# A hexagonal convolution block on one core: the wrap copies moved from GpSimd to VectorE

## The chip, the cores and the metric

The kernel runs on one core of a Trainium2 chip. The metric is the time on the device in microseconds, from the start to the end of one execution; less is better.

## What is computed

The input x is fp32 with 2048 images of 64 channels and 16 x 16 pixels. Each image is normalised by group (32 groups of 2 channels), three convolutions of stride 2 with masked 4 x 4 kernels of 5 taps each are applied, their results are interleaved into one 16 x 16 image, and this is added to x. Ahead of the convolutions 30 pixels on the border of the padded image are overwritten with 30 other pixels of the same image (the grid is a hexagonal one that wraps around). This overwriting is what the change is about.

```python
xp = jnp.pad(x, ((0, 0), (0, 0), (1, 1), (1, 1)))
xp = xp.at[:, :, DST_R, DST_C].set(xp[:, :, SRC_R, SRC_C])
up = _conv(xp, w_up * jnp.asarray(_UP), b_up)
left = _conv(xp, w_left * jnp.asarray(_LEFT), b_left)
right = _conv(xp, w_right * jnp.asarray(_RIGHT), b_right)
out = jnp.zeros((B, O, 16, 16), x.dtype)
out = out.at[:, :, 0::2, 0::2].set(up)
out = out.at[:, :, 1::2, 0::2].set(left)
out = out.at[:, :, 1::2, 1::2].set(right)
...
x = x + _L0_conv_ref(_gn(x), ...)
```

## The kernel before

The batch is cut into 64 chunks of 32 images. A chunk is a tile of 128 partitions (two images' 64 channels) by 16 pairs of images by 256 pixels, 2 MB, in one of 8 slots of `xs`. All semaphores are written by hand, and each engine runs its own program in order. For one chunk k:

- SP loads chunk k into its slot (L167), and later stores the slot (L173), in which the result has been added. After store(k) it waits for the store before it and issues the load of chunk k+7.
- DVE takes statistics of two images at a time, `bn` (BATCH_NORM_STATS2, L222, 8 per chunk). `moments(k)` (L230 to L243) swaps neighbouring channels' statistics with a stream shuffle and ends in `var`. `norms(k)` (L251 to L265) turns ACT's square root into `rstd` and `nmr`. `normalise(k)` (L270) writes the first 8 pairs, normalised, into the padded image `tn` (two buffers, k % 2) and increments `t_dve` (for chunk 0 DVE takes 9 pairs and ACT 7). Between the small operations of moments(k) and norms(k) stand the statistics of chunk k+1, which fill the waits for one's own results: one behind the shuffle, one behind the operation ahead of var, two behind var, then one each behind the reciprocal and the three operations that follow it.
- ACT waits for var and takes the square root, `root(k)` (L303). Then it evacuates the four PSUM banks of chunk k-2 into `res` with the bias, `evacuate` (L338, 10 instructions), and then normalises pairs 8 to 15 of chunk k into `tn`, `normalise` (L309, 8 instructions), and increments `t_act`. `normalise` on both engines also waits until PE has finished chunk k-2.
- POOL waits for `t_dve` and `t_act` and copies the border pixels inside `tn`: `wrap(k)` (L404), five copies of 128, 128, 128, 64 and 32 elements per partition. It then increments `t_ready`. Ahead of wrap(k) it adds the four banks of chunk k-2 to the slot of `xs`, `add` (L393, 12 instructions); the last add of a bank lets ACT overwrite `res`, and that of the fourth lets SP store.
- PE waits for `t_ready` and convolves, `convolve` (L449, about 244 matmuls, with a small one at L461 that takes up the waits), into one of two sets of four banks. The last chunk is convolved, evacuated, added and stored in two halves.

So wrap(k) on POOL stands between both normalisations of chunk k and PE. On DVE, moments(k+1) follow normalise(k) with no wait for ACT.

Of the kernel before, what the change touches and what calls it, by code (L numbers as in the profile page):

```python
# [15 lines left out]
G = 16  # L16
NCHUNK = B // (2 * G)
SLOTS = 8
LAG = 2
# [7 lines left out]
T_PAIR = 17 * TP  # L27
# [28 lines left out]
NB = len(BANKS)  # L56
# [23 lines left out]
def view(tensor, at, dims, first=0, parts=P):  # L80

    full = tensor[:, ]
    row = full.ap[0][0]
    return bass.AP(full.tensor, full.offset + first * row + at, [[row, parts]] + [list(d) for d in dims])


def hex_conv(nc, x, w_up, b_up, w_left, b_left, w_right, b_right, out):
    ctx = ExitStack()
    with ctx:
# [10 lines left out]
        tn = [sb(f"tn{b}", [P, G * T_PAIR], F32) for b in range(2)]  # L100
# [32 lines left out]
        bn_done = sem("bn_done")  # L133
# [4 lines left out]
        t_dve = sem("t_dve")  # L138
        t_act = sem("t_act")
# [71 lines left out]
        @block.vector  # L211
        def _(dve):
            def bn(k, u0, u1):

                if k >= NCHUNK:
                    return
                s = k % SLOTS
                if u0 == 0 and k:
                    dve.wait_ge(loaded[s], 16 * (k // SLOTS + 1))
                for u in range(u0, u1):  # L220
                    both = view(xs, (s * G + 2 * u) * PIX, [(1, PIX), (PIX, 2)])
                    last = nc.vector.bn_stats(stats[:, k % 2, 2 * u:2 * u + 2].rearrange("p g a -> p (g a)"), both)  # L222
                if u1 == G // 2:
                    last.then_inc(bn_done, 1)

            def moments(k, ahead):

                done = STAT_OPS * k
                own = stats[:, k % 2]
                nc.vector.stream_shuffle(mate[:].rearrange("p g a -> p (g a)"), own.rearrange("p g a -> p (g a)"),  # L230
                                         [p ^ 1 for p in range(32)]).then_inc(stat_step, 1)
                bn(ahead, 0, 1)
                dve.wait_ge(stat_step, done + 1)
                nc.vector.tensor_tensor(gap[:], own[:, :, 1], mate[:, :, 1], ALU.subtract).then_inc(stat_step, 1)  # L234
                nc.vector.tensor_tensor(m2[:], own[:, :, 2], mate[:, :, 2], ALU.add).then_inc(stat_step, 1)  # L235
                nc.vector.tensor_tensor(msum[:], own[:, :, 1], mate[:, :, 1], ALU.add).then_inc(stat_step, 1)  # L236
                dve.wait_ge(stat_step, done + 2)
                nc.vector.scalar_tensor_tensor(gap2[:], gap[:], float(PIX // 2), gap[:],  # L238
                                               op0=ALU.mult, op1=ALU.mult).then_inc(stat_step, 1)
                bn(ahead, 1, 2)  # L240
                dve.wait_ge(stat_step, done + 5)

                nc.vector.scalar_tensor_tensor(var[:], gap2[:], EPS * GROUP, m2[:],  # L243
                                               op0=ALU.add, op1=ALU.add).then_inc(var_ready, 1)
                bn(ahead, 2, 4)

            def norms(k, ahead):

                done = STAT_OPS * k + 5
                dve.wait_ge(std_ready, k + 1)  # L250
                nc.vector.reciprocal(small[:, 0], std[:]).then_inc(stat_step, 1)  # L251
                bn(ahead, 4, 5)
                dve.wait_ge(stat_step, done + 1)
                nc.vector.scalar_tensor_tensor(small[:, 1], var[:], -0.5 / GROUP, small[:, 0],  # L254
                                               op0=ALU.mult, op1=ALU.mult).then_inc(stat_step, 1)
                bn(ahead, 5, 6)
                dve.wait_ge(stat_step, done + 2)
                nc.vector.tensor_tensor(small[:, 2], small[:, 1], small[:, 0], ALU.mult).then_inc(stat_step, 1)  # L258
                bn(ahead, 6, 7)
                dve.wait_ge(stat_step, done + 3)  # L260
                nc.vector.scalar_tensor_tensor(rstd[:], small[:, 2], 1.5, small[:, 0],  # L261
                                               op0=ALU.add, op1=ALU.mult).then_inc(stat_step, 1)
                bn(ahead, 7, 8)
                dve.wait_ge(stat_step, done + 4)
                nc.vector.scalar_tensor_tensor(nmr[:], msum[:], -0.5, rstd[:],  # L265
                                               op0=ALU.mult, op1=ALU.mult).then_inc(norm_ready, 1)

            def t_pairs(b, s, g0, g1):
                for g in range(g0, g1):
                    last = nc.vector.tensor_scalar(t_image(b, g), x_image(s, g), rstd[:, g:g + 1], nmr[:, g:g + 1],  # L270
                                                   ALU.mult, ALU.add)
                return last

            def normalise(k, pairs=GD):
                dve.wait_ge(norm_ready, k + 1)
                wait_t_free(dve, k)
                t_pairs(k % 2, k % SLOTS, 0, pairs).then_inc(t_dve, 1)

            for n in range(4):
                if n < 3:  # L280
                    dve.wait_ge(quarter[n], 16)
                else:
                    dve.wait_ge(loaded[0], 16)
                bn(0, QUARTER // 2 * n, QUARTER // 2 * (n + 1))
            dve.wait_ge(bn_done, 1)
            moments(0, NCHUNK)
            norms(0, NCHUNK)
            normalise(0, GD0)
            bn(1, 0, G // 2)
            dve.wait_ge(bn_done, 2)  # L290

            for k in range(1, NCHUNK):
                moments(k, k + 1)
                norms(k, k + 1)
                normalise(k)
                if k + 1 < NCHUNK:
                    dve.wait_ge(bn_done, k + 2)

        @block.scalar
        def _(act):  # L300
# [69 lines left out]
        @block.gpsimd  # L370
        def _(pool):
            nc.gpsimd.memset(blank[:].bitcast(F32), 0.0)
            nc.gpsimd.memset(ident[:], 0.0).then_inc(cleared, 1)
            for at in (0, (NTAP + 1) * C):
                nc.gpsimd.memset(used[:, at:at + C], 0.0)
            for t in tn:

                nc.gpsimd.memset(view(t, t_at(1, 17), [(T_PAIR, G), (TP, HW), (1, 2)]), 0.0)
                nc.gpsimd.memset(view(t, t_at(1, 0), [(T_PAIR, G), (1, 1)]), 0.0)
                nc.gpsimd.memset(view(t, t_at(17, 1), [(T_PAIR, G), (1, TP - 1)]), 0.0)  # L380
            pool.wait_ge(cleared, 1)
            nc.gpsimd.affine_select(out=ident[:], in_=ident[:], compare_op=ALU.not_equal, fill=1.0,
                                    base=0, pattern=[[-1, C]], channel_multiplier=1).then_inc(cleared, 1)

            def add(k, s, j, g0=0, pairs=G):

                pool.wait_ge(bank_empty, PREP_BANKS + NB * k + j + 1)
                at = BANK_AT[j]
                for t, r0, c0, rows, dr, dc, w in BANKS[j]:
                    x0 = (s * G + g0) * PIX + HW * (2 * r0 + OUT_AT[t][0]) + 2 * c0 + OUT_AT[t][1]  # L390
                    xstep = 2 * HW * dr + 2 * dc
                    onto = view(xs, x0, [(PIX, pairs), (xstep, rows), (2, w)])
                    last = nc.gpsimd.tensor_tensor(onto, view(res, at, [(rows * w, pairs), (w, rows), (1, w)]),  # L393
                                                   onto, ALU.add)
                    at += rows * w * pairs
                last.then_inc(bank_added, 1)

            def wrap(k):

                b = k % 2  # L400
                pool.wait_ge(t_dve, k + 1)
                pool.wait_ge(t_act, k + 1)
                for dst, src, dims in WRAPS:
                    last = nc.gpsimd.tensor_copy(view(tn[b], dst, [(T_PAIR, G)] + [(d, n) for d, _, n in dims]),  # L404
                                                 view(tn[b], src, [(T_PAIR, G)] + [(d, n) for _, d, n in dims]))
                last.then_inc(t_ready, 1)

            for k in range(NCHUNK):
                if k >= LAG:
                    for j in range(NB):  # L410
                        add(k - LAG, (k - LAG) % SLOTS, j)
                wrap(k)
            for j in range(NB):
                add(NCHUNK - LAG, (NCHUNK - LAG) % SLOTS, j)
            for half in range(2):
                for j in range(NB):
                    add(NCHUNK - 1 + half, SLOTS - 1, j, G // 2 * half, G // 2)
# [91 lines left out]
```

## Time and profile before

| | us |
|---|---|
| median of 3 runs | 757.45 (756.86 to 758.77) |
| the profiled execution | 756.86 |
| its span, first to last instruction | 755.1 |

Busy in the span: PE 704.7 us (93%), its weight loads 635.4 (84%), DVE 676.3 (90%), ACT 576.4 (76%), POOL 489.1 (65%). The 16 DMA engines move 269.7 MB, 357 GB/s over the span, and the granted clock of TensorE is 0.992 of full speed. Busy time says how much work an engine has. It doesn't say which wait ends last in a chunk; for that one reads the timeline of a single chunk, from the last piece of one normalisation to the next, and asks of each instruction what it was waiting for. The releaser in brackets behind an instruction names that.

### The profile page before, as it was taken

Reading aid. Unit: us, or ns where it says so; the run is one execution under the profiler, and the core shown is the slowest. Engines: PE = TensorE matmul, PEld = TensorE weight load, DVE = VectorE, ACT = ScalarE, POOL = GpSimd, SP = SyncE. Lnnn points to the kernel's source line nnn. Section 1 sums busy time; section 2 is a strip of 40 time slices with the busy share of each in tenths; the row PEclk is TensorE's granted clock in tenths of the full one; section 3 lists DMA queues with packets and bytes.
Section 4 is the critical chain, followed back from the end, with each engine's and each line's share of the span. In section 5 each row is a group of like instructions: output and inputs, shape, how many; then the busy total and the mean of one; then the engine's idle time right before and its main releaser. Section 6 shows DMA issues by size and latency. Waiting matters only on the chain.

```text
span 755.1 us, 36563 instructions
## 1 busy us (share of the span) xinstructions
PE 704.7 (93%) x15762; PEld 635.4 (84%) x15762; DVE 676.3 (90%) x1793; ACT 576.4 (76%) x1258; POOL 489.1 (65%) x1115
## 2 busy tenths in 40 slices
PE   0999999999999999999999999999999999999974
PEld 0888999899899989998988888898888888888864
DVE  5899999999999999989989999999999999999900
ACT  2687787778777877788787787787787787787853
POOL 1177667766776677667567567667667667667663
PEclk9999999999999999999999999999999999999996
DMA  9999999999999999999999999999999999999983
GB/s 261 328 360 378 377 382 377 368 359 369 364 367 380 366 364 365 364 357 369 363 361 370 369 375 371 366 377 366 375 372 364 378 369 372 362 379 372 357 288 121
DMA packets 265022, 269.68 MB, mean 357 GB/s; under 512 B 2640, under 2 KB 264784, under 8 KB 264976
## 3 DMA queue, kind: packets, MB, share of 16 engines
q1 hardware_dynamic: 264976, 269.23, 104.4%
q14 instruction: 37, 0.30, 0.1%
q8 instruction: 9, 0.15, 0.1%
HBM read 135.01 MB, written 134.22 MB: 357 GB/s over the span
## 4 chain that ended last, share of the span: by engine, by line
DMA 51%; PE 40%; ACT 2%; issue 2%; DVE 2%; POOL 1%; SPq 1%; POOLq 0%; ACTq 0%
PE bank L449 38%; DMA xs<-in_x 29%; DMA out<-xs 20%; DMA xs<-in_L_conv_w_right 2%; POOL xs L393 1%; ACT res L338 1%; DVE stats L222 1%; PE bank L428 1%; PE bank L461 1%; ACT tn L309 1%; SPq L173 0%; ACT xs L351 0%; SPq L177 0%; DVE m L235 0%; POOL tn L404 0%
## 5 line engine op out<-in xcount | busy, mean ns | idle before, releaser
L449 PE MATMUL bank<-tn,wts 64*64 64x192 f32 (+5 forms) x15600 | 690.3, 323 | 8.0 <-issue 8.0
L449 PEld LDWEIGHTS bank<-tn,wts 64*64 64x64 f32 x15600 | 616.1, 137 | 42.7 <-issue 8.1
L393 POOL TENSOR_TENSOR xs<-res,xs 128x192 f32<-128x192 f32 (+6 forms) x780 | 389.7, 537 | 80.1 <-ACT res L338 80.0
L222 DVE BATCH_NORM_STATS2 stats<-xs 128x6 f32<-128x512 f32 x512 | 346.9, 690 | 39.3 <-DMA xs<-in_x 39.3
L338 ACT ACTIVATE res<-bank,bias 64x512 f32<-64x512 f32 (+6 forms) x650 | 304.1, 468 | 73.1 <-PE bank L449 64.0
L309 ACT ACTIVATE tn<-xs,nmr,rstd 128x256 f32<-128x256 f32 x511 | 258.9, 592 | 5.4 <-DVE nmr L265 3.8
L404 POOL COPY tn<-tn 128x128 f32<-128x128 f32 (+2 forms) x320 | 97.9, 361 | 180.3 <-ACT tn L309 180.3
L270 DVE TENSOR_SCALAR tn<-xs,rstd,nmr 128x256 f32<-128x256 f32 x513 | 207.4, 474 | 2.3
L303 ACT ACTIVATE std<-var 128x16 f32<-128x16 f32 x64 | 13.4, 210 | 90.2 <-DVE var L243 90.2
L461 PEld LDWEIGHTS bank<-blank 128*128 128x128 f16 x130 | 12.5, 96 | 49.1 <-issue 42.0
L461 PE MATMUL bank<-blank 128*128 128x2 f16 x130 | 23.0, 177 | 15.3 <-POOL tn L404 14.4
L261 DVE SCALAR_TENSOR_TENSOR rstd<-small 128x16 f32<-128x16 f32 x64 | 31.9, 498 | 0.1
L265 DVE SCALAR_TENSOR_TENSOR nmr<-msum,rstd 128x16 f32<-128x16 f32 x64 | 26.2, 410 | 0.1
L428 PE MATMUL bank<-ident,xs 64*128 64x64 f32 x32 | 7.1, 419 | 18.6 <-ACT xs L351 18.6
L254 DVE SCALAR_TENSOR_TENSOR small<-var,small 128x16 f32<-128x16 f32 x64 | 24.4, 381 | 0.1
L258 DVE TENSOR_TENSOR small<-small 128x16 f32<-128x16 f32 x64 | 22.7, 355 | 0.1
L428 PEld LDWEIGHTS bank<-ident,xs 64*128 64x128 f32 x32 | 6.9, 329 | 18.6 <-ACT xs L351 18.6
L235 DVE TENSOR_TENSOR m<-stats,mate 128x16 f32<-128x16 f32 x64 | 19.0, 297 | 0.0
L236 DVE TENSOR_TENSOR msum<-stats,mate 128x16 f32<-128x16 f32 x64 | 17.6, 275 | 0.0
L251 DVE RECIPROCAL small<-std 128x16 f32<-128x16 f32 x64 | 14.9, 233 | 0.7 <-ACT std L303 0.7
L238 DVE SCALAR_TENSOR_TENSOR gap<-gap 128x16 f32<-128x16 f32 x64 | 14.5, 226 | 0.0
L234 DVE TENSOR_TENSOR gap<-stats,mate 128x16 f32<-128x16 f32 x64 | 13.0, 203 | 0.1
(18 smaller groups left out, 35.8 us busy)
## 6 DMA issues: line engine op xcount, KB each, us to landing
xs<-in_x SPq DMA_DIRECT2D x63, 2048.0 KB, 16.9
out<-xs SPq DMA_DIRECT2D x63, 2048.0 KB, 17.1
xs<-in_x SPq DMA_DIRECT2D x4, 512.0 KB, 5.7
out<-xs SPq DMA_DIRECT2D x2, 1024.0 KB, 5.3
xs<-in_L_conv_w_up SPq DMA_DIRECT2D x1, 256.0 KB, 8.3
xs<-in_L_conv_w_left SPq DMA_DIRECT2D x1, 256.0 KB, 9.0
xs<-in_L_conv_w_right SPq DMA_DIRECT2D x1, 256.0 KB, 11.3
bias<-in_L_conv_b_up SPq DMA_DIRECT2D x2, 0.2 KB, 7.5
```

What stands on the lines that cost most here:

```text
L222: last = nc.vector.bn_stats(stats[:, k % 2, 2 * u:2 * u + 2].rearrange("p g a -> p (g a)"), both)
L254: nc.vector.scalar_tensor_tensor(small[:, 1], var[:], -0.5 / GROUP, small[:, 0], op0=ALU.mult, op1=ALU.mult).then_inc(stat_step, 1)
L258: nc.vector.tensor_tensor(small[:, 2], small[:, 1], small[:, 0], ALU.mult).then_inc(stat_step, 1)
L261: nc.vector.scalar_tensor_tensor(rstd[:], small[:, 2], 1.5, small[:, 0], op0=ALU.add, op1=ALU.mult).then_inc(stat_step, 1)
L265: nc.vector.scalar_tensor_tensor(nmr[:], msum[:], -0.5, rstd[:], op0=ALU.mult, op1=ALU.mult).then_inc(norm_ready, 1)
L270: last = nc.vector.tensor_scalar(t_image(b, g), x_image(s, g), rstd[:, g:g + 1], nmr[:, g:g + 1], ALU.mult, ALU.add)
L309: last = nc.scalar.activation(t_image(k % 2, g), x_image(k % SLOTS, g), ACT.Identity, bias=nmr[:, g:g + 1], scale=rstd[:, g:g + 1])
L338: last = nc.scalar.activation(res[onto, BANK_AT[j] + at:BANK_AT[j] + at + cols], psum[NB * b + j][banks, at:at + cols], ACT.Identity, bias ...
L393: last = nc.gpsimd.tensor_tensor(onto, view(res, at, [(rows * w, pairs), (w, rows), (1, w)]), onto, ALU.add)
L404: last = nc.gpsimd.tensor_copy(view(tn[b], dst, [(T_PAIR, G)] + [(d, n) for d, _, n in dims]), view(tn[b], src, [(T_PAIR, G)] + [(d, n) fo ...
L449: last = nc.tensor.matmul(psum[bank + j][to:to + C, at:at + cols], wts[first:first + C, NT * rect[0] + n, :], taps(b, rect, tap, g0, pairs ...
L461: nc.tensor.matmul(psum[j][:, BANK_COLS[j % NB]:BANK_COLS[j % NB] + 2], blank[:], blank[:, 0:2], start=True, stop=True, skip_group_check=True)
```

## The change

The five copies of wrap(k) move from POOL to DVE, where they stand behind normalise(k). DVE waits for t_act of chunk k ahead of them. The statistics 6 and 7 of chunk k+1 leave norms(k) and stand between normalise(k) and wrap(k). The wait for bn_done of chunk k+1, which stood at the end of the loop's body, now stands ahead of the last copy. Chunk 0's wrap stands ahead of the statistics of chunk 1. POOL only adds. ACT, PE and SP keep their programs.

```diff
@@ norms(k, ahead), DVE
                 nc.vector.tensor_tensor(small[:, 2], small[:, 1], small[:, 0], ALU.mult).then_inc(stat_step, 1)
-                bn(ahead, 6, 7)
                 dve.wait_ge(stat_step, done + 3)
                 nc.vector.scalar_tensor_tensor(rstd[:], small[:, 2], 1.5, small[:, 0],
                                                op0=ALU.add, op1=ALU.mult).then_inc(stat_step, 1)
-                bn(ahead, 7, 8)
                 dve.wait_ge(stat_step, done + 4)
...
@@ DVE
+            def wrap(k, ahead):
+                b = k % 2
+                dve.wait_ge(t_dve, k + 1)
+                dve.wait_ge(t_act, k + 1)
+                for n, (dst, src, dims) in enumerate(WRAPS):
+                    if n == len(WRAPS) - 1 and ahead < NCHUNK:
+
+                        dve.wait_ge(bn_done, ahead + 1)
+                    last = nc.vector.tensor_copy(view(tn[b], dst, [(T_PAIR, G)] + [(d, n) for d, _, n in dims]),
+                                                 view(tn[b], src, [(T_PAIR, G)] + [(d, n) for _, d, n in dims]))
+                last.then_inc(t_ready, 1)
...
             normalise(0, GD0)
+            wrap(0, NCHUNK)
             bn(1, 0, G // 2)
...
                 normalise(k)
-                if k + 1 < NCHUNK:
-                    dve.wait_ge(bn_done, k + 2)
+                bn(k + 1, 6, G // 2)
+                wrap(k, k + 1)
...
@@ POOL
-            def wrap(k):
-
-                b = k % 2
-                pool.wait_ge(t_dve, k + 1)
-                pool.wait_ge(t_act, k + 1)
-                for dst, src, dims in WRAPS:
-                    last = nc.gpsimd.tensor_copy(view(tn[b], dst, [(T_PAIR, G)] + [(d, n) for d, _, n in dims]),
-                                                 view(tn[b], src, [(T_PAIR, G)] + [(d, n) for _, d, n in dims]))
-                last.then_inc(t_ready, 1)
-
-            for k in range(NCHUNK):
-                if k >= LAG:
-                    for j in range(NB):
-                        add(k - LAG, (k - LAG) % SLOTS, j)
-                wrap(k)
-            for j in range(NB):
-                add(NCHUNK - LAG, (NCHUNK - LAG) % SLOTS, j)
+            for k in range(NCHUNK - 1):
+                for j in range(NB):
+                    add(k, k % SLOTS, j)
```

DVE, before, from the end of the norms of one chunk to the var of the next, with the semaphores that each row waits for:

```order
L258 TENSOR_TENSOR small<-small 128x16 [waits stat_step]
L222 BN_STATS stats<-xs 128x6
L261 SCALAR_TENSOR_TENSOR rstd<-small 128x16 [waits stat_step]
L222 BN_STATS stats<-xs 128x6
L265 SCALAR_TENSOR_TENSOR nmr<-msum,rstd 128x16 [waits stat_step]
L270 TENSOR_SCALAR tn<-xs,rstd,nmr 128x16x16 [waits bank_full3,bank_full2,norm_ready]
L270 TENSOR_SCALAR tn<-xs,rstd,nmr 128x16x16 x7
L230 STREAM_SHUFFLE mate<-stats 128x48 [waits bn_done]
L222 BN_STATS stats<-xs 128x6 [waits loaded5]
```

The shuffle that opens the moments follows the eight normalisations and waits for nothing of ACT's. The same place now:

```order
L258 TENSOR_TENSOR small<-small 128x16 [waits stat_step]
L260 SCALAR_TENSOR_TENSOR rstd<-small 128x16 [waits stat_step]
L263 SCALAR_TENSOR_TENSOR nmr<-msum,rstd 128x16 [waits stat_step]
L268 TENSOR_SCALAR tn<-xs,rstd,nmr 128x16x16 [waits bank_full3,bank_full2,norm_ready]
L268 TENSOR_SCALAR tn<-xs,rstd,nmr 128x16x16 x7
L222 BN_STATS stats<-xs 128x6 x2
L285 COPY tn<-tn 128x16x2x4 [waits t_act,t_dve]
L285 COPY tn<-tn 128x16x2x4 x2
L285 COPY tn<-tn 128x16x2x2
L285 COPY tn<-tn 128x16x2 [waits bn_done]
L230 STREAM_SHUFFLE mate<-stats 128x48
L222 BN_STATS stats<-xs 128x6 [waits loaded4]
```

The two statistics have moved behind the normalisations, and five copies, the first of which waits for ACT's t_act, stand ahead of the shuffle. POOL, before, between the last adds of one chunk and the first of the next:

```order
L393 TENSOR_TENSOR xs<-res,xs 128x16x2x2
L404 COPY tn<-tn 128x16x2x4 [waits t_act,t_dve]
L404 COPY tn<-tn 128x16x2x4 x2
L404 COPY tn<-tn 128x16x2x2
L404 COPY tn<-tn 128x16x2
L393 TENSOR_TENSOR xs<-res,xs 128x16x3x6 [waits bank_empty]
```

And now:

```order
L405 TENSOR_TENSOR xs<-res,xs 128x16x2x2
L405 TENSOR_TENSOR xs<-res,xs 128x16x2x3
L405 TENSOR_TENSOR xs<-res,xs 128x16x2x2
L405 TENSOR_TENSOR xs<-res,xs 128x16x3x6 [waits bank_empty]
L405 TENSOR_TENSOR xs<-res,xs 128x16x2x6
```

The adds of one chunk follow those of the one before, with no wait for t_act or t_dve between them.

## Rows read from the trace of the kernel before

**Rows 1.** The page's part 4, the chain that ended last, by engine.

```profile
DMA 51%; PE 40%; ACT 2%; issue 2%; DVE 2%; POOL 1%; SPq 1%; POOLq 0%; ACTq 0%
```

**Rows 2.** Windows: stretch, busy us of PE, PEld, DVE, ACT, POOL, clock, DMA share, GB/s.

```profile
200.00:300.00 100.00, 100.00 (x2253) 90.19 (x2249) 99.63 (x259) 80.05 (x174) 71.17 (x159) 1.00 1.07 367
...
500.00:600.00 100.00, 96.26 (x2167) 86.80 (x2161) 92.87 (x247) 79.85 (x171) 67.28 (x150) 1.00 1.08 372
```

**Rows 3.** Waits of ACT and of DVE: us in total, times, the longest.

```profile
ACT std L303 <- DVE var L243: 90.2, 38, 10.1
...
DVE stats L222 <- DMA xs<-in_x: 39.3, 41, 4.4
```

**Rows 4.** Timeline, 508 to 520 us: start, duration, instruction [idle before, releaser].

```profile
508.33 0.59 ACT L309 ACTIVATE tn<-xs,nmr,rstd 128x256 f32<-128x256 f32 x1
...
508.76 0.71 DVE L222 BATCH_NORM_STATS2 stats<-xs 128x6 f32<-128x512 f32 x1 [0.76 <-DMA xs<-in_x]
509.05 1.53 POOL L404 COPY tn<-tn 128x128 f32<-128x128 f32 x5 [2.30 <-ACT tn L309]
...
510.71 0.17 PE L461 MATMUL bank<-blank 128*128 128x2 f16 x1 [0.43 <-POOL tn L404]
...
510.96 0.15 DVE L243 SCALAR_TENSOR_TENSOR var<-gap,m 128x16 f32<-128x16 f32 x1
...
511.15 0.22 ACT L303 ACTIVATE std<-var 128x16 f32<-128x16 f32 x1 [2.23 <-DVE var L243]
511.27 4.87 ACT L338 ACTIVATE res<-bank,bias 128x480 f32<-128x480 f32 x10
512.00 6.06 POOL L393 TENSOR_TENSOR xs<-res,xs 128x288 f32<-128x288 f32 x12 [1.41 <-ACT res L338]
...
515.68 0.38 DVE L265 SCALAR_TENSOR_TENSOR nmr<-msum,rstd 128x16 f32<-128x16 f32 x1
516.09 3.07 DVE L270 TENSOR_SCALAR tn<-xs,rstd,nmr 128x256 f32<-128x256 f32 x8
516.17 4.06 ACT L309 ACTIVATE tn<-xs,nmr,rstd 128x256 f32<-128x256 f32 x8
```

**Rows 5.** Timeline of DVE, 206 to 208 us.

```profile
206.35 0.20 DVE L230 STREAM_SHUFFLE mate<-stats 128x48 f32<-128x48 f32 x1
...
207.07 0.16 DVE L234 TENSOR_TENSOR gap<-stats,mate 128x16 f32<-128x16 f32 x1
207.16 0.17 DVE L235 TENSOR_TENSOR m<-stats,mate 128x16 f32<-128x16 f32 x1
...
208.04 0.16 DVE L243 SCALAR_TENSOR_TENSOR var<-gap,m 128x16 f32<-128x16 f32 x1
```

**Rows 6.** Timeline of the start, 14 to 33 us.

```profile
14.63 0.18 DVE L261 SCALAR_TENSOR_TENSOR rstd<-small 128x16 f32<-128x16 f32 x1
14.84 0.17 DVE L265 SCALAR_TENSOR_TENSOR nmr<-msum,rstd 128x16 f32<-128x16 f32 x1
15.05 2.99 DVE L270 TENSOR_SCALAR tn<-xs,rstd,nmr 128x256 f32<-128x256 f32 x9
...
18.45 3.56 ACT L309 ACTIVATE tn<-xs,nmr,rstd 128x256 f32<-128x256 f32 x7
...
21.21 4.92 DVE L222 BATCH_NORM_STATS2 stats<-xs 128x6 f32<-128x512 f32 x8 [3.17 <-DMA xs<-in_x]
...
27.10 0.70 DVE L222 BATCH_NORM_STATS2 stats<-xs 128x6 f32<-128x512 f32 x1 [0.72 <-DMA xs<-in_x]
...
32.93 4.06 ACT L309 ACTIVATE tn<-xs,nmr,rstd 128x256 f32<-128x256 f32 x8 [3.85 <-DVE nmr L265]
```

**Rows 7.** Timeline of the end, 714 to 726 us.

```profile
714.21 4.98 DVE L270 TENSOR_SCALAR tn<-xs,rstd,nmr 128x256 f32<-128x256 f32 x8
...
721.75 1.54 POOL L404 COPY tn<-tn 128x128 f32<-128x128 f32 x5 [1.28 <-ACT tn L309]
...
725.15 0.18 PE L461 MATMUL bank<-blank 128*128 128x2 f16 x1
```

## The prediction

> **What bounds the kernel now.** I read the windows first, then the chain, then one chunk in the timeline of each half of the run. The chain of what ended last is DMA for 51% and PE for 40% [rows 1]: that is two regimes one after the other, and the windows show where they part. From 200 to 300 us PE is busy for all of 100 us, and DVE for 99.6; from 500 to 600 us PE is down to 96.3 and DVE to 92.9, with the DMA share above 1 in both [rows 2]. In the first regime PE sets the step of one chunk; in the second the loads and stores do. There DVE waits for a load in nearly every chunk: 39.3 us over 41 waits [rows 3]. The step is then 11.31 us: ACT's last normalisation of a chunk ends at 508.33 + 0.59 = 508.92, that of the next at 516.17 + 4.06 = 520.23 [rows 4]. Over the whole kernel the mean follows from the first and the last of these ends: chunk 1 at 32.93 + 4.06 = 36.99 [rows 6], chunk 63 about 0.12 us before POOL's wrap of it starts, 721.75 - 0.12 = 721.63 [rows 7], 62 steps, so **11.04 us** each. The share of the engines doesn't decide the case. What decides is which work in one chunk stands in a row, and that is in the timeline.
>
> ACT works in order on each chunk: root, evacuations of the chunk two before, normalisation of pairs 8 to 15. It is busy 9 of 11.3 us and idles before the root, waiting for DVE's var: 90.2 us over 38 waits [rows 3], 2.23 us in the chunk shown [rows 4]. Today that wait is set by the load (bn waits 0.76 us for it at 508.76) and by nothing that ACT did before: DVE starts the moments of a chunk without asking for t_act. POOL alone asks for t_act, and its wraps, 1.53 us at 509.05, delay only PE, by 0.43 us at 510.71 [rows 4].
>
> **The change, part by part.**
>
> *The closed loop.* The wrap now stands on DVE between normalise(k) and moments(k+1), and waits for t_act of chunk k. Behind it in DVE's order are the shuffle, the first statistics, and var of chunk k+1. ACT's root of k+1 waits for that var, and behind the root stand the evacuations of k-1 and the normalisation of k+1, whose end releases the next wrap. So a ring closes that was open before. No buffer and no earlier load can loosen it, since every member is of one chunk or the next. Its length, each term from a row:
>
> 1. ACT's end to the waiting engine's start: 508.92 to 509.05 for POOL today, 0.12 us; I take the same for DVE [rows 4].
> 2. The five copies: W, below.
> 3. Shuffle to the end of var, with POOL at rest: 206.35 to 208.04 + 0.16, 1.85 us [rows 5].
> 4. Var's end at 511.11 to the start of the evacuations at 511.27, the root between them: 0.16 us.
> 5. The evacuations to the start of the normalisation: 511.27 to 516.17, 4.90 us.
> 6. The normalisation: 4.06 us. Terms 4 to 6 are read in [rows 4].
>
> Without W that is 0.12 + 1.85 + 0.16 + 4.90 + 4.06 = **11.09 us**, already above today's mean step of 11.04. Whatever W is comes on top.
>
> *W.* The trace has no DVE copy of these tiles. Its DVE instructions in a row, start to start, POOL at rest: 16 elements 0.09 us (207.07 to 207.16) [rows 5]; 256 elements, nine in 2.99, (2.99 - 0.08)/9 = 0.323; 512 elements, eight in 4.92, 0.61 [rows 6], and I use 0.62. The price grows with the elements. Between 16 and 256 it is 0.00097 us an element: 128 elements 0.20, 64 elements 0.14, 32 elements 0.11. Three of the first and one of each of the others: **W = 0.84 us**. Bounds: half the elements per copy, by the same line (0.14, 0.14, 0.14, 0.11, 0.09), 0.61 us; as slow as on POOL, 1.53 us [rows 4]. I take 0.84, as strided reads cost nothing extra where the trace has them: the statistics read two images 256 elements apart in turn and still cost 0.62 for 512.
>
> The Trainium skill, VectorE: DVE Perf Modes, section Mode 2×_2P, says that a single-source copy from SBUF to SBUF whose outermost dimension is even handles two fp32 elements a cycle through both ports. The copies have 16 pairs outermost, so by it W would be nearer to 0.6; the TENSOR_SCALAR of 256 elements would fall under the same rule and doesn't look like it, at 0.323 against 0.62 for twice the elements [rows 6]. What it would give is the second case below.
>
> The copies will find POOL at rest. Its adds start 0.73 us after the evacuations and last 6.06 (512.00) [rows 4], so they end 6.8 us after that start, and ACT ends 8.96 after it.
>
> *The two statistics moved behind normalise.* They cost 2 × 0.62 = 1.24 us and cover ACT's normalisation, so they are hidden as long as DVE is done when ACT is. In norms each stood behind a small operation (0.09 + 0.62 us), which now waits bare for its result (14.63 to 14.84, 0.21 us) [rows 6]: 0.50 less each, and norms gets 1.0 us shorter. That wins nothing: nmr was just in time for ACT's evacuations (515.68 + 0.38 = 516.06 against 516.17) [rows 4] and now waits for them. DVE's own time in the ring: its normalisation started 516.09 - 511.27 = 4.82 after the evacuations, now 3.82; it takes 3.07, some 0.5 more because two more of its eight stand beside adds (4.98/8 - 0.32 = 0.3 each by [rows 7]), and then 1.24: done at 8.6, against ACT's 8.96 + 0.12 = 9.08. ACT ends last, by 0.4 to 0.5 us.
>
> *POOL without wraps.* POOL is shorter by 1.53 us a chunk, and it bounds nothing. Beside its copies DVE needed 508.76 to 511.11, 2.35 us, from the first statistic to the end of var [rows 4]; term 3 is the 1.85 with POOL at rest and has that relief in it, 0.5 us at least.
>
> *PE and DMA.* PE needs at most 0.963 × 11.31 = 10.9 us a chunk [rows 2] and gets one every 11.9; it waits about a microsecond for t_ready and nobody waits for PE. DMA at one chunk per 11.9 us is below the rate at which it was saturated. SP's stores follow the adds, which come with the new step.
>
> **The sum.** The step is 11.09 + 0.84 = **11.93 us**. Start: the wrap of chunk 0 follows ACT's end at 18.45 + 3.56 = 22.01, takes until 22.97, then the eight statistics of chunk 1 (4.96) until 27.93. The first of chunk 2 starts at 28.04 instead of 27.10, which is 0.94 later, and norms gives back 1.0: I keep 36.99 for the end of ACT's normalisation of chunk 1 [rows 6]. From there 61 steps of 11.93 give 764.7 for chunk 62. The last step has no statistics inside the moments and is about 1.0 shorter: 764.7 + 10.93 = 775.6 for chunk 63. The wrap ends 0.12 + 0.84 later, at 776.6, and PE has just finished chunk 62 by then. In the old trace PE began chunk 63 at 725.15 [rows 7] and the span ended at 755.1, 29.95 later, a tail of PE, ACT, POOL and the last stores that the change doesn't touch. 776.6 + 0.1 + 29.95 = 806.7 of span; the profiled execution took 756.86 with a span of 755.1, so 1.8 us lie around it: **808.5 us**. The median of the runs shown is 0.6 above the profiled one: I say **809**.
>
> **The rivals.**
>
> *A copy moves two elements at a time.* W = 0.61, the step 11.70, 61 × 0.23 = 14 us less: 795 us. For it: DVE's TENSOR_SCALAR suffers beside POOL's adds, 4.98 us for eight at 714.21 against 0.323 each alone [rows 6 and 7], as if it used a port that POOL also uses. Against: its price alone. The Trainium skill, SBUF — State Buffer, section Who interferes with whom, names that port pair as shared and exclusive; the trace agrees with 0.62 against 0.32.
>
> *The copies are as slow as POOL's.* W = 1.53, 61 × 0.69 = 42 us more: 851 us. Nothing on DVE in the trace is that slow for its elements.
>
> *DVE ends after ACT and is the bound.* If all eight of its normalisations cost as at 714.21 (4.98 in place of 3.57), DVE is done 3.82 + 4.98 + 1.24 = 10.0 us after the evacuations began, and the step grows by 0.96 to 12.9: 868 us. It decides once DVE loses more than 0.4 us to the adds; a part of that is likelier than all of it. For it: more of the normalisation now stands beside adds. Against: the adds end where they ended.
>
> *Not slower.* The wrap would have to vanish in the 2.23 us that ACT idles before its root. The loads would then still set 11.31 us in the second half, and the earlier lead of the first half is eaten by the loads anyway. Total about 756 us, a microsecond of tail saved. The point where it decides is W = 0.22 us (11.31 - 11.09), under half the lower bound.
>
> **How the numbers follow.** Chances: the forecast 0.63, two elements at a time 0.20, POOL's price 0.06, DVE the bound 0.07, not slower 0.04. The range takes the first two whole, with a tenth of a microsecond of error in a step either way (61 × 0.1 = 6 us) and the smaller part of a DVE that ends late: 785 to 833. About 0.3% is what a measurement of this kernel can tell from no change. Of the not slower case 0.03 is within it and 0.01 faster; the rest, 0.96, is slower.
>
> **What would show it.** In the new profile ACT's normalisations should end 11.9 us apart from chunk 2 to the end, with no change of regime at 300 us; DVE's wait for a load should be gone; the first copy of each wrap should be released by ACT's L321, ACT's root by DVE's var with about 2.9 us idle before it, and PE should idle about 1 us a chunk for the wrap. Five copies should take 0.84 us. I am wrong if the first copy starts with ACT long done (DVE is the bound), or if the step stays at 10.8 in the first half, which would mean that the ring isn't one.

## The result and the profile after

| | us |
|---|---|
| before, median | 757.15 (754.88 to 758.77, 4 runs) |
| after, median | 799.62 (798.47 to 800.12, 4 runs) |
| ratio after to before | 1.0561, 95% interval 1.0531 to 1.0591 |
| the profiled execution of after | 800.35, span 798.6 |

The kernel became 5.6% slower. The prediction had 809, the range 785 to 833.

The page of after, busy times and the chain that ended last by engine and by line:

```profile
PE 707.6 (89%) x15762; PEld 638.7 (80%) x15762; DVE 720.5 (90%) x2113; ACT 579.3 (73%) x1258; POOL 397.6 (50%) x795
...
ACT 63%; DVE 22%; issue 10%; PE 2%; DMA 2%; SPq 0%; DVEq 0%; ACTq 0%; POOL 0%; POOLq 0%
ACT tn L321 32%; ACT res L350 30%; DVE stats L222 10%; DVE tn L285 6%; PE bank L447 2%; DVE mate L230 2%; DMA xs<-in_L_conv_w_right 2%; DVE m L235 1%; DVE msum L236 1%; DVE var L243 1%; DVE gap L238 1%; DVE gap L234 1%; ACT xs L363 0%; ACTq L341 0%; SPq L177 0%
```

Before, the chain was DMA and PE [rows 1]; now it is ACT's normalisation and evacuations with DVE's wrap and moments between them. ACT carries the chain and is busy for 73% of the time, less than DVE and PE: the busy share alone would have pointed at the wrong engine. No engine is at 100% in the windows either, and the two halves of the run are now alike. The columns are those of [rows 2]:

```profile
200.00:300.00 100.00, 91.27 (x2058) 82.17 (x2053) 94.90 (x284) 74.43 (x159) 50.49 (x100) 1.00 1.07 356
500.00:600.00 100.00, 92.24 (x2037) 83.18 (x2036) 95.31 (x280) 74.87 (x160) 52.27 (x101) 1.00 1.07 355
```

Waits of ACT, of DVE and of PE in after (us in total, times, longest):

```profile
ACT std L315 <- DVE var L243: 185.0, 64, 11.3
...
DVE tn L285 <- ACT tn L321: 35.4, 64, 3.6
DVE stats L222 <- DMA xs<-in_x: 8.7, 4, 4.3
...
PE bank L459 <- DVE tn L285: 58.5, 60, 1.8
```

ACT's wait for var was 90.2 us [rows 3] and is 185.0, now in every chunk. DVE waits for ACT in every chunk, about 0.5 us, where it never did. Its 39.3 us of waiting for loads [rows 3] are 8.7, all in the first 15 us. PE waits a microsecond a chunk for the wrap. The loads no longer set the pace. In the SP queue issuing one 2 MB store took 5.4 to 6.5 us through most of the run before, and takes 0.38 us now (508.58 below).

One step in the timeline of after, which answers to [rows 4]:

```profile
508.58 0.38 SPq L173 DMA_DIRECT2D out<-xs  x1
508.95 1.31 DVE L222 BATCH_NORM_STATS2 stats<-xs 128x6 f32<-128x512 f32 x2
...
510.72 0.86 DVE L285 COPY tn<-tn 128x128 f32<-128x128 f32 x5 [0.46 <-ACT tn L321]
...
511.50 0.20 DVE L230 STREAM_SHUFFLE mate<-stats 128x48 f32<-128x48 f32 x1
...
511.71 0.17 PE L459 MATMUL bank<-blank 128*128 128x2 f16 x1 [1.01 <-DVE tn L285]
...
513.19 0.16 DVE L243 SCALAR_TENSOR_TENSOR var<-gap,m 128x16 f32<-128x16 f32 x1
...
513.38 0.21 ACT L315 ACTIVATE std<-var 128x16 f32<-128x16 f32 x1 [2.76 <-DVE var L243]
513.50 4.86 ACT L350 ACTIVATE res<-bank,bias 128x480 f32<-128x480 f32 x10
514.23 6.14 POOL L405 TENSOR_TENSOR xs<-res,xs 128x288 f32<-128x288 f32 x12 [5.67 <-ACT res L350]
...
517.38 3.46 DVE L268 TENSOR_SCALAR tn<-xs,rstd,nmr 128x256 f32<-128x256 f32 x8
...
518.39 4.05 ACT L321 ACTIVATE tn<-xs,nmr,rstd 128x256 f32<-128x256 f32 x8
```

Read it as a ring. ACT ended the normalisation at 510.62 (the root started 2.76 us after that, at 513.38). The copies run from 510.72 to the shuffle at 511.50, var ends at 513.35, the evacuations start at 513.50, the next normalisation at 518.39 and ends at 522.44. That is 11.82 us, and from chunk 2 to chunk 62 every distance between two such ends lies between 11.80 and 11.86. Before, they were 10.78 on average in the first half and about 11.3 in the second.

### The profile page after: what moved, and what is told of

Its sections match the earlier page's. It is cut to its first block, busy times and chain, and to the rows that moved or that the text cites. A ratio compares the mean times of both kernels' runs of the same rounds, so it can differ in the third digit from the quotient of the medians.

```text
span 798.6 us, 36563 instructions
## 1 busy us (share of the span) xinstructions
PE 707.6 (89%) x15762; PEld 638.7 (80%) x15762; DVE 720.5 (90%) x2113; ACT 579.3 (73%) x1258; POOL 397.6 (50%) x795
## 4 chain that ended last, share of the span: by engine, by line
ACT 63%; DVE 22%; issue 10%; PE 2%; DMA 2%; SPq 0%; DVEq 0%; ACTq 0%; POOL 0%; POOLq 0%
ACT tn L321 32%; ACT res L350 30%; DVE stats L222 10%; DVE tn L285 6%; PE bank L447 2%; DVE mate L230 2%; DMA xs<-in_L_conv_w_right 2%; DVE m L235 1%; DVE msum L236 1%; DVE var L243 1%; DVE gap L238 1%; DVE gap L234 1%; ACT xs L363 0%; ACTq L341 0%; SPq L177 0%
## 5 line engine op out<-in xcount | busy, mean ns | idle before, releaser
L447 PE MATMUL bank<-tn,wts 64*64 64x192 f32 (+6 forms) x15600 | 691.3, 323 | 3.9 <-issue 3.9
L447 PEld LDWEIGHTS bank<-tn,wts 64*64 64x64 f32 x15600 | 619.4, 137 | 36.3 <-issue 4.0
L405 POOL TENSOR_TENSOR xs<-res,xs 128x192 f32<-128x192 f32 (+6 forms) x780 | 394.8, 542 | 395.5 <-ACT res L350 395.2
L222 DVE BATCH_NORM_STATS2 stats<-xs 128x6 f32<-128x512 f32 x512 | 341.7, 691 | 8.7 <-DMA xs<-in_x 8.7
L268 DVE TENSOR_SCALAR tn<-xs,rstd,nmr 128x256 f32<-128x256 f32 x513 | 221.0, 501 | 2.3
L315 ACT ACTIVATE std<-var 128x16 f32<-128x16 f32 x64 | 13.9, 217 | 185.0 <-DVE var L243 185.0
L285 DVE COPY tn<-tn 128x128 f32<-128x128 f32 (+2 forms) x320 | 56.6, 253 | 35.5 <-ACT tn L321 35.4
L459 PEld LDWEIGHTS bank<-blank 128*128 128x128 f16 x130 | 12.5, 96 | 95.0 <-issue 90.2
L459 PE MATMUL bank<-blank 128*128 128x2 f16 x130 | 22.9, 176 | 59.4 <-DVE tn L285 58.5
L254 DVE SCALAR_TENSOR_TENSOR small<-var,small 128x16 f32<-128x16 f32 x64 | 28.9, 452 | 0.1
L230 DVE STREAM_SHUFFLE mate<-stats 128x48 f32<-128x48 f32 x64 | 13.1, 205 | 0.0
L235 DVE TENSOR_TENSOR m<-stats,mate 128x16 f32<-128x16 f32 x64 | 11.2, 175 | 0.0
L236 DVE TENSOR_TENSOR msum<-stats,mate 128x16 f32<-128x16 f32 x64 | 11.1, 174 | 0.0
L238 DVE SCALAR_TENSOR_TENSOR gap<-gap 128x16 f32<-128x16 f32 x64 | 10.8, 169 | 0.0
```

Source lines behind the costliest of these rows:

```text
L285: last = nc.vector.tensor_copy(view(tn[b], dst, [(T_PAIR, G)] + [(d, n) for d, _, n in dims]), view(tn[b], src, [(T_PAIR, G)] + [(d, n) fo ...
L447: last = nc.tensor.matmul(psum[bank + j][to:to + C, at:at + cols], wts[first:first + C, NT * rect[0] + n, :], taps(b, rect, tap, g0, pairs ...
L459: nc.tensor.matmul(psum[j][:, BANK_COLS[j % NB]:BANK_COLS[j % NB] + 2], blank[:], blank[:, 0:2], start=True, stop=True, skip_group_check=True)
```

## The experiments

In each, "the step" is the mean distance of the ends of ACT's normalisations in the middle of the run, worked out from the trace. Ratios are to the kernel before, with 95% intervals. "Ring open" means that var of a chunk no longer waits for ACT's normalisation of the chunk before; "ring closed" means that it does.

**1. The wrap behind var.** The ring is opened by order alone.

```diff
# moments(k, ahead), on after
                 nc.vector.scalar_tensor_tensor(var[:], ...).then_inc(var_ready, 1)
+                if k > 1:
+                    wrap(k - 1)
                 bn(ahead, 2, 4)
...
# the loop
                 bn(k + 1, 6, G // 2)
-                wrap(k, k + 1)
+                if k + 1 < NCHUNK:
+                    dve.wait_ge(bn_done, k + 2)
+            wrap(NCHUNK - 1)
```

> Base: the kernel after. The wrap of chunk k stands on DVE behind var of chunk k+1 instead of ahead of its shuffle; the work on DVE is the same, the statistics 6 and 7 stay where the change put them, and the result is the reference's. Theory (the ring: ACT's normalisation, wrap, moments, root, evacuations, normalisation): var no longer waits for t_act, the ring is open, the step falls from 11.82 us back to what PE and the loads allow, and the time is 754 to 760 us. Rival (DVE has too much work: 0.78 us of copies more in every chunk): moving the copies changes nothing, 790 to 800 us.

Measured 759.79 us, 1.0044 (1.0017 to 1.0072). The same five copies on the same engine cost 40 us less when they stand further on: it is their place, not their work, that makes most of the loss. Run 6 shows the same with the copies left where they are. The step, though, is 11.13 throughout and not 10.78 and 11.3: neither PE nor the loads set it. The page of this run, the chain by engine, and its timeline:

```profile
DVE 86%; issue 6%; PE 5%; DMA 1%; ACT 1%; SPq 0%; POOL 0%; POOLq 0%; DVEq 0%; ACTq 0%
...
505.82 0.16 DVE L243 SCALAR_TENSOR_TENSOR var<-gap,m 128x16 f32<-128x16 f32 x1
505.90 0.87 DVE L284 COPY tn<-tn 128x128 f32<-128x128 f32 x5
506.02 0.22 ACT L316 ACTIVATE std<-var 128x16 f32<-128x16 f32 x1 [2.06 <-DVE var L243]
506.14 4.87 ACT L351 ACTIVATE res<-bank,bias 128x480 f32<-128x480 f32 x10
...
506.86 6.01 POOL L406 TENSOR_TENSOR xs<-res,xs 128x288 f32<-128x288 f32 x12 [5.11 <-ACT res L351]
```

DVE doesn't wait any more (5.4 us in all, at the start) and is itself the bound. The copies end just before the adds start.

**2. The wait without the copies.** The other side of the same test: no copy on DVE, only its wait for t_act, and the two statistics where the change put them.

```diff
# on before, with bn(6, 7) and bn(7, 8) taken out of norms
                 normalise(k)
+                bn(k + 1, 6, G // 2)
+                dve.wait_ge(t_act, k + 1)
```

> Base: the kernel before. The five copies stay on POOL; the statistics 6 and 7 stand behind normalise as in the change, and DVE waits there for t_act of the same chunk, with nothing else behind the wait than the moments. Theory (the ring): the ring is closed without the copies in it: 0.10 + 1.85 + 0.16 + 4.89 + 4.06 = 11.04 us, and about 0.6 more because the moments now stand beside POOL's copies (2.35 us instead of 1.74 from the first statistic to the end of var): a step of 11.5 to 11.7, 782 to 795 us. Rival (it is DVE's work that costs): no work was added to DVE, 755 to 760 us.

Measured 778.52 us, 1.0284 (1.0234 to 1.0334), step 11.46. That is 21 us more with no work added to DVE. Not all of it is the wait's: run 4 below is this kernel without the wait, and at 767.67 us it has 10 of the 21 already, from DVE's own path. The wait adds the other 11. Both time and step are a little under the ranges I gave: from the shuffle to the end of var it is 506.20 to 508.53, 2.33 us instead of 1.85, so POOL's copies beside the moments cost 0.48 and not 0.6; and the shuffle starts 0.03 us after ACT's end, not 0.10. DVE's wait and its timeline:

```profile
DVE mate L230 <- ACT tn L309: 25.8, 62, 0.6
...
502.11 4.06 ACT L309 ACTIVATE tn<-xs,nmr,rstd 128x256 f32<-128x256 f32 x8
...
506.20 0.21 DVE L230 STREAM_SHUFFLE mate<-stats 128x48 f32<-128x48 f32 x1
506.29 1.51 POOL L404 COPY tn<-tn 128x128 f32<-128x128 f32 x5 [2.20 <-ACT tn L309]
...
508.38 0.15 DVE L243 SCALAR_TENSOR_TENSOR var<-gap,m 128x16 f32<-128x16 f32 x1
```

0.03 + 2.33 + 0.15 + 4.89 + 4.06 = 11.46: the ring's sum holds here too.

**3. The wrap alone, and 4. the statistics alone.** The change taken apart. Run 3 is after with statistics 6 and 7 back in norms, run 4 is before with them behind normalise.

```diff
# 3, on after: bn(ahead, 6, 7) and bn(ahead, 7, 8) stand in norms again
-                bn(k + 1, 6, G // 2)
                 wrap(k, k + 1)
...
# 4, on before: both are taken out of norms
                 normalise(k)
+                bn(k + 1, 6, G // 2)
```

> Base: the kernel after, with the statistics 6 and 7 back in norms, so that the wrap alone has moved. Theory: the two statistics are in nobody's way in either place; the ring is the same 11.82 us a step, 798 to 803 us (nmr is about as late as the end of the evacuations, so a little more is possible). Rival (the moved statistics fill DVE just ahead of the wrap and delay it): clearly under 798 us, towards 785.

> Base: the kernel before, with the statistics 6 and 7 behind normalise and the wrap left on POOL: the other half of the change alone. Theory: DVE has 0.75 us to spare in the second half and nothing waits for it there; 755 to 760 us. Rival (moving them costs by itself, as two waits in norms stand bare): 765 us or more.

Run 3: 800.8 us, 1.0585 (1.0532 to 1.0638), step 11.82: the whole loss. DVE then waits 78.8 us for ACT instead of 35.4, since the two statistics are done elsewhere. Run 4: 767.67 us, 1.0142 (1.0092 to 1.0191), step 11.29, where I expected no change. The statistics were not free. Timeline of run 4, DVE's moments and POOL:

```profile
500.04 1.52 POOL L403 COPY tn<-tn 128x128 f32<-128x128 f32 x5 [2.20 <-ACT tn L308]
500.31 0.18 DVE L234 TENSOR_TENSOR gap<-stats,mate 128x16 f32<-128x16 f32 x1
...
500.41 0.42 DVE L235 TENSOR_TENSOR m<-stats,mate 128x16 f32<-128x16 f32 x1
500.76 0.43 DVE L236 TENSOR_TENSOR msum<-stats,mate 128x16 f32<-128x16 f32 x1
501.11 0.29 DVE L238 SCALAR_TENSOR_TENSOR gap<-gap 128x16 f32<-128x16 f32 x1
501.33 0.69 DVE L222 BATCH_NORM_STATS2 stats<-xs 128x6 f32<-128x512 f32 x1
```

With 1.3 us more between normalise and the moments, the four small operations fall beside POOL's copies: 500.31 to 501.33, 1.02 us, against four times 0.09 in the first half of before [rows 5]. That is 0.66 us more. The rival's reason, the bare waits in norms, isn't it: from the reciprocal to the normalisation DVE takes 2.89 us here (503.25 to 506.14) and took 4.41 in before (209.34 to 213.75), and the two statistics that left cost 1.34 in their new place, so that exchange alone would win 0.2. DVE then has no pause in a chunk and sets 11.29; it makes 89% of this run's chain. So before had DVE close to the limit in its first half too (99.6% busy, [rows 2]). It had 10.78 there with the moments over, at 208.20, when POOL's copies began at 209.18. In the kernel after this loss isn't there, as POOL has no copies.

**5. Every copy twice.**

```diff
# wrap, on after
+                    nc.vector.tensor_copy(view(spare, dst, ...), view(tn[b], src, ...))
                     last = nc.vector.tensor_copy(view(tn[b], dst, ...), view(tn[b], src, ...))
```

> Base: the kernel after. Each of the five copies is made twice, first into a spare tile that nobody reads, then as before; the result is the reference's. Theory (W is a member of the ring in every one of some 62 steps): W grows by 0.78 us, the step to 12.60, the time by 48 to 848 us (845 to 852). Rival (the copies fit into DVE's 0.5 us of waiting for t_act, or ACT's 2.76 us of waiting hide them): under 825 us.

Measured 850.75 us, 1.1247 (1.1203 to 1.1291), step 12.59: W counts in full, 0.77 us a step, 48.7 us up to ACT's last normalisation (818.35 against 769.68). ACT's wait for var grew to 233.0 us and DVE's for ACT stayed at 36.3, so neither pause absorbs any of it:

```profile
ACT std L318 <- DVE var L244: 233.0, 64, 11.3
...
DVE spare L286 <- ACT tn L324: 36.3, 64, 3.6
```

The rest of the 51 us comes behind that end, where the last wrap, now ten copies, stands beside adds as the last wrap of after does.

**6. The copies without the wait.** DVE does the same amount of copying in the same place, and nothing there waits for ACT.

```diff
# wrap, on after
                 dve.wait_ge(t_dve, k + 1)
-                dve.wait_ge(t_act, k + 1)
...
-                    last = nc.vector.tensor_copy(view(tn[b], dst, ...), view(tn[b], src, ...))
+                    last = nc.vector.tensor_copy(view(spare, dst, ...), view(spare, src, ...))
...
# PE, ahead of each convolve
                     pe.wait_ge(t_ready, 2 * i + b + 1)
+                    pe.wait_ge(t_act, 2 * i + b + 1)
```

> Base: the kernel after. The five copies stand in the same place on DVE but read and write a spare tile and do not wait for t_act; PE waits for t_act itself. The border pixels are therefore not copied, and the output lacks the wrap. The amount of work on DVE is that of the kernel after, only the wait is gone. Theory (the ring): 754 to 760 us. Rival (DVE's work): 790 us or more.

Measured 765.28 us, 1.0118 (1.0083 to 1.0153), step 11.26. The time lies outside both of my figures, and each reading has a part. The wait, and with it the ring, accounts for 34 of the 42 us; the other 8 are DVE's own path, which at 11.26 us a chunk is above the mean of 11.04 that the kernel before managed. The chain of this run, by engine:

```profile
DVE 91%; PE 3%; DMA 3%; issue 1%; SPq 1%; POOL 0%; ACT 0%; POOLq 0%
```

Of the 11.82 of after, DVE's 0.46 to 0.55 us of waiting is what lies between.

**7. Nine pairs on DVE.**

```diff
-GD = 8
+GD = 9
```

> Base: the kernel after, with 9 pairs of every chunk normalised on DVE and 7 on ACT instead of 8 and 8. Theory: ACT's member of the ring gets 0.49 us shorter and DVE's own way through the chunk 0.32 longer. DVE was done 0.43 us ahead of ACT, so DVE ends last by about 0.3 us and the step falls by only 0.2: 11.6 us, 784 to 790 us. Rival (ACT alone decides): the whole 0.49 us, 768 to 771 us. Rival (DVE was the bound already): slower by 0.32 us a step, about 819 us.

Measured 785.23 us, 1.0384 (1.0352 to 1.0416), step 11.57. DVE waits for ACT for 6.2 us in all, down from 35.4: the bound has gone from the ring to DVE after 0.25 us of the 0.49:

```profile
DVE tn L285 <- ACT tn L321: 6.2, 2, 4.4
```

This is the slack that the prediction put at 0.4 to 0.5 us, used up.

**8. The wrap two statistics later.** As run 1, with the wrap behind bn(ahead, 2, 4) instead of ahead of it.

```diff
                 bn(ahead, 2, 4)
+                if k > 1:
+                    wrap(k - 1)
```

> Base: the kernel after, with the wrap of chunk k two statistics later than in the run behind var: behind statistics 2 and 3 of chunk k+2's moments place. The ring is open as well, but the copies now stand beside POOL's adds, where the last wrap of the kernel after took 2.58 us instead of 0.78. Theory: not the ring but DVE itself becomes the bound, with 1.5 to 1.8 us more a chunk than behind var: a step of 11.5 to 12.3, 775 to 825 us. Rival (only the ring matters): 754 to 760 us, as behind var.

(The place is behind the two statistics that follow var.) Measured 828.26 us, 1.095 (1.0905 to 1.0995), step 12.2, the slowest of all placings and 3 us outside what I gave, though the ring is open: DVE makes 87% of the chain. Its timeline and its groups by line:

```profile
507.52 2.92 DVE L284 COPY tn<-tn 128x128 f32<-128x128 f32 x5
510.35 0.24 DVE L253 RECIPROCAL small<-std 128x16 f32<-128x16 f32 x1
...
L284 DVE COPY tn<-tn 128x128 f32<-128x128 f32 (+2 forms) x320 | 181.4, 640 | 7.2 <-ACT tn L322 7.1
```

The same five copies take 2.83 us from first start to the reciprocal, where run 1 has 0.77: each one stands beside an add of POOL. 1.2 us further on in the program costs 69 us.

**9. Behind var, statistics back.** Run 1 and run 3 together: the wrap on DVE behind var, statistics 6 and 7 in norms as before.

> Base: the run behind var, with the statistics 6 and 7 back in norms, where the kernel before has them. Behind var DVE never waited and set the step at 11.13 us; the statistics alone, moved, had cost DVE about 0.5 us a chunk (10.78 to 11.29). Theory (both losses add up, and each is undone by its own edit): DVE falls to 10.6 to 10.8 us, the loads set the second half again at 11.3, and the time is 755 to 758 us, the same as before. Rival (the copies cost DVE more than POOL's absence gives back): about 11.1 us throughout, 759 us or more.

Measured 756.39 us, 0.999 (0.9974 to 1.0005): no difference to before can be told. The steps are 10.78 again in the first half, and about 11.4 in the part with the loads. Its windows:

```profile
200.00:300.00 100.00, 100.00 (x2261) 90.29 (x2255) 98.22 (x305) 81.17 (x174) 58.73 (x113) 1.00 1.07 368
500.00:600.00 100.00, 95.31 (x2120) 85.55 (x2124) 91.26 (x286) 78.95 (x170) 53.49 (x108) 1.00 1.07 369
```

POOL is now busy for 59 us of 100 instead of 71, and nothing is won by it: PE and then the loads set the pace as before. No version here beats the kernel before.

**10. What a DVE copy costs.** Two larger copies ahead of the wrap, to ask after the rival of two elements at a time.

```diff
# wrap, on after, from chunk 2 on
+                for g0, dims, frm in ((0, [(144, 2), (4, 32)], [(1, 8), (8, 2), (16, 32)]),
+                                      (G // 2, [(1, 64)], [(64, 8), (1, 64)])) if k > 1 else ():
+                    nc.vector.tensor_copy(view(spare, g0 * T_PAIR, [(T_PAIR, G // 2)] + dims),
+                                          view(wts[:].rearrange("p n c -> p (n c)"), 0, frm))
```

> Base: the kernel after. Ahead of the five copies of each wrap from chunk 2 on stand two copies of 512 elements per partition into a spare tile that nobody reads, one with every element apart from the next (steps of 16 elements in, 4 out), one with runs of 64 in a row; each has 8 outermost. The result is the reference's. It asks whether a DVE copy moves one element at a time or two, which in the kernel after decided between W = 0.84 and 0.61 us. One at a time, by the step from 32 to 128 elements in the kernel after (about 0.9 ns an element): 0.5 to 0.6 us for each from start to start, the step 12.9 to 13.0, 865 to 875 us. Two at a time: 0.3 us each, the step 12.4 to 12.5, 835 to 843 us. If the strided one alone is slow, strides are what costs.

One run, 854.21 us, beside 754.21 for the kernel before on the same chip; step 12.67, which is 11.82 and the 0.86 us that the two take. The timeline of one wrap:

```profile
506.20 0.95 DVE L284 COPY spare<-wts 128x512 f32<-128x512 f32 x2 [0.49 <-ACT tn L326]
507.07 0.86 DVE L290 COPY tn<-tn 128x128 f32<-128x128 f32 x5
```

Instruction by instruction (start times in us from the trace): the strided copy starts at 506.202, the one in rows at 506.736, the wrap's first at 507.072; in the next chunk 518.888, 519.403 and 519.738. So 0.52 us for 512 elements apart, 0.34 for 512 in rows of 64. The third outcome that I had named came: the strides are what costs. The wrap's copies have no two elements side by side (17, 20 and 37 apart in the three large ones). They go at the rate of the strided copy: 128 elements take 0.184 us and 64 take 0.12, which is 1.0 ns for each element more, as 0.52 us for 512 is 1.0 ns; the copy in rows has 0.66.

## Why the prediction was right, and what it had wrong

*The ring.* Its terms against after: signal 0.12, measured 0.10; W 0.84, measured 0.78; shuffle to var 1.85, measured 1.85; to the evacuations 0.16 and 0.15; evacuations 4.90 and 4.89; normalisation 4.06 and 4.05. The sum 11.93 and 11.82. Runs 1, 2, 5 and 6 show that it is a ring: open it by order, and 40 us are gone; take the wait out and keep the copies, and 34 are gone; close it without the copies, and 11 us come on top of the 10 of run 4, with a step that is again the ring's sum; lengthen it by 0.77, and 51 come.

*W.* The price line from other instructions was 7% too high: 128 elements cost 0.183 us from start to start (510.722 to 510.905), not 0.20. That it came so near is partly luck. Its reason was that strided reads cost nothing extra. That held for the statistics and does not hold for copies (run 10): the line's 0.97 ns an element happens to be the price of a strided copy, while a copy of 512 in rows would be 0.57 us by that line and takes 0.34. Over 61 steps the 0.11 us of the whole ring is 6.7 us, most of the 9 between 809 and 800. The Trainium skill, VectorE: DVE Perf Modes, section Mode 2×_2P, would have had two elements a cycle for the wrap's copies and for both of run 10's, as the outermost dimension is even in all. The two of run 10 differ by half, 0.34 and 0.52 us for 512 elements, so at most the one with 64 in a row goes by that rule as it stands. Whether the strided one handles two at a time and is held up, or one at a time, no run here settles.

*The ends.* Their errors were up to 3.8 us and nearly cancelled, which is luck: of the 8.1 us between the span forecast (806.7) and measured (798.6) the ring makes 6.7 and the ends together 1.4. ACT's normalisation of chunk 1 ended at 37.60, not 36.99. The last wrap was said to stand beside nothing. It stood beside the adds of chunk 62, as ACT evacuates those at once after its last normalisation:

```profile
769.59 4.86 ACT L350 ACTIVATE res<-bank,bias 128x480 f32<-128x480 f32 x10
769.79 2.58 DVE L285 COPY tn<-tn 128x128 f32<-128x128 f32 x5 [2.69 <-ACT tn L321]
770.30 5.77 POOL L405 TENSOR_TENSOR xs<-res,xs 128x288 f32<-128x288 f32 x12 [2.62 <-ACT res L350]
...
772.43 0.18 PE L459 MATMUL bank<-blank 128*128 128x2 f16 x1 [1.75 <-DVE tn L285]
```

2.58 us instead of 0.84; this term was mis-sized because the rule "POOL is at rest" was worked out for the middle and not for the end. On the other side the tail from PE's start took 798.6 - 772.43 = 26.2 us instead of 29.95. PE ran through the same matmuls of the last chunk, 480 in both traces, in 17.7 us instead of 21.5. The difference is in pauses that the profile marks as issue: 2.05 and 4.19 us in before, 2.51 in after. The granted clock doesn't explain it: in both it was at half for 6.8 us of that stretch, a mean of 0.84 and 0.81. What causes the pauses stays open. The lines of before, then of after:

```profile
728.25 2.05 issue
...
733.14 4.19 issue
...
785.90 3.69 PE L447 MATMUL bank<-tn,wts 64*64 64x56 f32 x128 [2.51 <-issue]
```


*The two statistics.* "Hidden as long as DVE is done when ACT is" held for this kernel (run 3, same time) and failed as a general statement (run 4, 1.4% slower on the kernel before, where no ring hides them). DVE's normalisation started 3.88 us after the evacuations (3.82 in the prediction) and took 3.46 (3.57), and DVE was done 0.46 us ahead of ACT (0.4 to 0.5).

*DVE's own work.* The prediction treated it as a rival with a chance of 0.07 and a price from the worst row. It is nearer than that: DVE's chunk without any wait is 11.26 us (run 6), so with the wait gone the change would still lose about 1%. The prediction had this path only as the 0.4 to 0.5 us by which DVE is done ahead of ACT, and didn't draw from it that DVE would then be the bound, above 11.04.

*The rivals.* Not slower: would have needed W under 0.22 us, and W was 0.78. POOL's price for W is found only where POOL is at work: 2.58 and 2.83 us, even above it.

## What to carry to other kernels

When an instruction moves to another in-order engine together with its wait, write down what stands behind it there and who waits for that, and follow it round: if it comes back to the releaser, add up the ring, since its sum is the new step whatever the busy shares say. The place within the engine's order is worth more than the choice of engine: the same five copies cost 2 us behind var (nothing with the two statistics left where they were), 42 ahead of the shuffle, and 71 two statistics behind var. And relieving an engine that is busy for 65% and sets nobody's pace gives nothing back: in run 9 POOL had a sixth less to do, and the time stayed.

## What the runs showed that was not expected

- A DVE copy of 512 fp32 elements takes 0.34 us with 64 in a row and 0.52 us with every element apart, read 64 bytes and written 16 bytes apart (run 10).
- Beside POOL's adds a DVE copy of 128 elements or fewer takes 0.57 us on average from start to start (2.83 for five, run 8) instead of 0.155 (0.78 for five, after). DVE's statistics, 0.69 us each, are the same everywhere.
- In runs 5 and 10 the granted clock of TensorE was no longer steady. Windows of run 5:

```profile
50.00:800.00 750.00, 669.08 (x14388) 597.61 (x14391) 714.56 (x2269) 528.14 (x1129) 364.09 (x711) 0.96 1.03 328
```

  The mean of 0.96 is made of stretches at 2.4 GHz and shorter ones at 1.2 GHz. PE had waited 85.2 us in 63 chunks for the wrap, 1.35 us each, against 58.5 in 60, 0.98 each, in after, where the clock in the windows above is 1.00. It cost the step nothing, as PE waits for the ring: run 5's 12.59 is the ring's sum with twice the copies.
